# A fused decoder layer on one core: Softplus for the step sizes, a fourth pair of products on GpSimd, shared C rows, two norms in one set of small operations

## The edit

- `POOL_PAIRS` gets pair 2 (steps 4 and 5). Eight steps of sixteen have their C product on GpSimd.
- `c_rep` has one place for each value of `pair % 4` in use (0 and 2), and both halves of a group use the same rows: two loads a group instead of three.
- The step size was Relu, Abs, Exp(-z) and Ln(1+z) on ScalarE and an addition on GpSimd, with an early load of the function table that has Exp and Ln. It is one Softplus for each half, both in step 7, read from PSUM. The multiplication by h stays on GpSimd, now in steps 9 and 11 for both halves of the next group.
- The third norm's statistics are in step 4 of the next iteration, and its small GpSimd operations (add, power, two products) are joined with those of the second norm, on eight columns in place of four, in step 6. ScalarE's second normalisation goes from step 7 to step 8, its third from step 0 to step 9.
- The queue of DMA issues is put in another order, with one semaphore for each half.

```diff
-    POOL_PAIRS = (0, 4, 6)
+    POOL_PAIRS = (0, 2, 4, 6)
+    C_PLACES = sorted({pair % NQ for pair in POOL_PAIRS})
...
-        c_rep = sb("c_rep", [P, 2, R])
+        c_rep = sb("c_rep", [P, len(C_PLACES), R])
-        rstd = sb("rstd", [P, 3, 5, NP])
+        rstd = sb("rstd", [P, 4, 3, NP])
...
-            def load_c(i, group):
-                use = group * len(POOL_PAIRS) + i
-                wait(sp, cs_pool, (use - 1) * 2)
-                spread_states(c_rep[:, use % 2, :], NS + N4 * (POOL_PAIRS[i] % NQ), group, c_loaded[use % 2])
+            def load_c(place, group):
+                q = C_PLACES[place]
+                last = max(pair for pair in POOL_PAIRS if pair % NQ == q)
+                if group > 0:
+                    sp.wait_ge(cs_pool, (group - 1) * POOL_STEPS + products(2 * last + 2, True))
+                spread_states(c_rep[:, place, :], NS + N4 * q, group, c_loaded[place])
...
-                def softplus_in(c):
-                    src = work(f"dt{c}")
-                    A(dt[:, c, :], src, ACT.Relu)
-                    A(za[:, c, :], src, ACT.Abs).then_inc(bank_read[bank_of(f"dt{c}", k)], 1)
-                def decay(c):
-                    act.wait_ge(bank_read[bank_of(f"dt{c}", k)], read(f"dt{c}", k))
-                    A(za[:, c, :], za[:, c, :], ACT.Exp, scale=-1.0).then_inc(sp_step, 1)
-                def logarithm(c):
-                    act.wait_ge(sp_step, (k + 1) * 4 + 1 + 2 * c)
-                    A(za[:, c, :], za[:, c, :], ACT.Ln, bias=1.0).then_inc(sp_step, 1)
+                def step_sizes():
+                    wait(act, u_ready, (k + 1) * NH2)
+                    for c in range(NH2):
+                        wait(act, dt_stored[c], (k + 1) * 16)
+                        A(dt[:, c, :], work(f"dt{c}"), ACT.Softplus).then_inc(bank_read[bank_of(f"dt{c}", k)], 1)
...
-                        nc.scalar.preload_act_table_set("natural_log_exp_and_others")
-                    if m == 6:
-                        wait(act, u_ready, (k + 1) * NH2)
-                        wait(act, dt_stored, (k + 1) * NH2 * 16)
-                        softplus_in(0)
                     if m == 7:
-                        softplus_in(1)
-                        decay(0)
-                    if m == 9:
-                        logarithm(0)
-                    if m == 10:
-                        decay(1)
-                        logarithm(1)
+                        step_sizes()
...
-                    if m == 7:
+                    if m == 8:
                         normalise(1, k - 2, r[:, 1, :, :], x2, x2_ready)
...
-                    if "V" in kk and m == 0:
+                    if "V" in kk and m == 9:
                         third_norm(k - 3)
...
-                    if n == 13:
-                        third_norm()
+                def first_v(n):
+                    if n == 4:
+                        third_norm(k - 3)
...
                     if "T" in kk and n == 2:
-                        inverse_deviation(0, k - 1)
+                        first_norm()
                     if "U" in kk and n == 6:
-                        inverse_deviation(1, k - 2)
-                    if "S" in kk and n == 2:
-                        step_size(1, k)
-                    if "S" in kk and n == 3:
-                        step_input(1, k)
-                    if "A" in kk and n == 10:
-                        step_size(0, k + 1)
-                    if "A" in kk and n == 11:
+                        second_norm("V" in kk)
+                    if "A" in kk and n == 9:
                         step_input(0, k + 1)
-                    if "U" in kk and n == 12:
+                    if "A" in kk and n == 11:
+                        step_input(1, k + 1)
+                    if "U" in kk and n == 13:
                         add_ffn()
-                    if "U" in kk and n == 15:
-                        inverse_deviation(2, k - 2)
                     if "A" in kk and n == 15:
                         dbu_of(0, k + 1)
```

More of the change, by code:

```diff
@@ L157, in decoder_layer @@
         brows = sb("brows", [SSP, R], BF16)
-        mhalf = sb("mhalf", [P, NP])
+        mhalf = sb("mhalf", [P, 2, NP])
         maski = sb("maski", [P, S], I32)
@@ L187, in decoder_layer @@
         dt = sb("dt", [P, NH2, R])
-        za = sb("za", [P, NH2, R])
         u = sb("u", [P, NH2, R])
@@ L204, in decoder_layer @@
         mv = sb("mv", [P, 3, NP, 2])
-        rstd = sb("rstd", [P, 3, 5, NP])
-        eps = sb("eps", [P, NP])
-        zero = sb("zero", [P, NP])
+        rstd = sb("rstd", [P, 4, 3, NP])
+        eps = sb("eps", [P, 2, NP])
+        zero = sb("zero", [P, 2, NP])
         unused = sb("unused", [P, NP])
@@ L234, in decoder_layer @@
         kbd_loaded = sem("kbd_loaded")
-        bc_stored, dt_stored, u_stored = sem("bc_stored"), sem("dt_stored"), sem("u_stored")
+        bc_stored, dt_stored, u_stored = (sem("bc_stored"), [sem(f"dt_half{i}_stored") for i in range(NH2)],
+                                           [sem(f"u_half{i}_stored") for i in range(NH2)])
         b_loaded = [sem(f"b{q}_loaded") for q in range(NQ)]
-        c_loaded = [sem(f"c{i}_loaded") for i in range(2)]
+        c_loaded = [sem(f"c{i}_loaded") for i in C_PLACES]
         dt_loaded = [sem(f"dt_half{i}_loaded") for i in range(NH2)]
@@ L252, in decoder_layer @@
         tg_ready = sem("tg_ready")
-        sp_step = sem("sp_step")
         exp_ready = sem("exp_ready")
@@ L264, in decoder_layer @@
         ln_stats = [sem(f"ln{i}_stats") for i in range(3)]
-        dt_ready = sem("dt_ready")
         u_ready = sem("u_ready")
@@ L352, in _ @@
                         spread_states(b_rep[:, q, :], N4 * q, k, b_loaded[q])
+                    load_c(1, k)
                 if "A" in kk and k + 2 < G:
@@ L355, in _ @@
                     sp.dma_start(x_in[:, :, :], x_rows[k + 2]).then_inc(x_loaded, 16)
-                if "V" in kk:
-                    sp.wait_ge(o_ready, k - 2)
-                    sp.dma_start(out_rows[k - 3], o[:, :, :]).then_inc(stored, 16)
                 if "T" in kk:
@@ L368, in _ @@
                 if "S" in kk:
+                    wait(sp, exp_ready, k * STEPS * 2)
+                    sp.wait_ge(dt_stored[1], (k + 1) * 16)
+                    spread_channels(dt_rep, dt_rows, k, 1, dt_loaded)
+                    sp.wait_ge(u_stored[1], (k + 1) * 16)
+                    spread_channels(u_rep, u_rows, k, 1, u_loaded)
                     if "T" in kk:
@@ L371, in _ @@
                     sp.dma_start(x_res[:, :, :], x_rows[k]).then_inc(xres_loaded, 16)
[L373 to L383, removed]
                 if "A" in kk:
@@ L386, in _ @@
                     sp.dma_start(bc_rows[nxt], ssp[DTR:SSP, nxt, :]).then_inc(bc_stored, 16)
-                    sp.wait_ge(bc_stored, (k + 2) * 16)
+                if "V" in kk and k < G:
+                    sp.wait_ge(o_ready, k - 2)
+                    sp.dma_start(out_rows[k - 3], o[:, :, :]).then_inc(stored, 16)
+                if "A" in kk:
+                    for c in range(NH2):
+                        sp.wait_ge(bank_read[bank_of(f"dt{c}", k)], read(f"dt{c}", k))
+                        sp.dma_start(dt_rows[nxt, c], dt[:, c, :]).then_inc(dt_stored[c], 16)
+                    sp.wait_ge(u_ready, (k + 1) * NH2 + 1)
+                    sp.dma_start(u_rows[nxt, 0], u[:, 0, :]).then_inc(u_stored[0], 16)
+                    wait(sp, exp_ready, (k * STEPS + HALF) * 2)
+                    sp.wait_ge(dt_stored[0], (k + 2) * 16)
+                    spread_channels(dt_rep, dt_rows, k + 1, 0, dt_loaded)
+                    wait(sp, dbu_ready, k * STEPS + HALF + 2)
+                    sp.wait_ge(bc_stored, (k + 2) * 16)
+                    spread_states(b_rep[:, 0, :], 0, k + 1, b_loaded[0])
+                    sp.wait_ge(u_stored[0], (k + 2) * 16)
+                    spread_channels(u_rep, u_rows, k + 1, 0, u_loaded)
+                    sp.wait_ge(u_ready, (k + 1) * NH2 + 2)
+                    sp.dma_start(u_rows[nxt, 1], u[:, 1, :]).then_inc(u_stored[1], 16)
+                    wait(sp, dbu_ready, k * STEPS + HALF + 4)
+                    spread_states(b_rep[:, 1, :], N4, k + 1, b_loaded[1])
                     load_c(0, k + 1)
@@ L391, in _ @@
                     sp.dma_start(ctx_in[:, :, :], ctx_rows[k + 1]).then_inc(ctx_loaded, 16)
[L392 to L405, removed]
+                if "V" in kk and k >= G:
+                    sp.wait_ge(o_ready, k - 2)
+                    sp.dma_start(out_rows[k - 3], o[:, :, :]).then_inc(stored, 16)
             sp.wait_ge(stored, (G + 1) * 16)
@@ L704, in normalise @@
                 def normalise(w, group, src, dst, done):
-                    act.wait_ge(rstd_ready[w], group + 1)
+                    if w < 2:
+                        act.wait_ge(rstd_ready[w], group + 1)
+                    elif group < G - 3:
+                        act.wait_ge(rstd_ready[1], group + 2)
+                    else:
```

(79 more changed lines are left out.)

## The computation

```python
raw, gate = split(x @ W_in)                       # 256 channels each
h = silu(conv(raw) + conv_b)
ts, Bmat, C = split(h @ W_x, [64, 80])            # 16 states
dt = softplus(ts @ W_dt + b_dt)                   # the step sizes
dA = exp(dt[..., None] * A)
dBu = dt[..., None] * Bmat[:, :, None, :] * h[..., None]
state = dA * state + dBu                          # along the 64 positions
y = einsum('bhd,bd->bh', state, C)
x1 = layernorm(x + ((y + h * D) * silu(gate)) @ W_out)
x2 = layernorm(x1 + cross_attention(x1, ctx))
out = layernorm(x2 + tanh(x2 @ W_ffn + bias))
```

## The kernel as it stood

| what | value |
|---|---|
| time, median of 3 runs | 1211.76 us (1211.44 to 1215.53) |
| profiled execution: time / span | 1211.91 us / 1210.1 us |
| VectorE (DVE) busy | 1088.8 us, 90% |
| GpSimd (POOL) busy | 997.8 us, 82% |
| TensorE (PE) busy | 943.0 us, 78% |
| ScalarE (ACT) busy | 786.6 us, 65% |
| DMA | 138.38 MB, mean 114 GB/s |
| waits of VectorE, 500 to 640 us | 1.5 for ACT `th`, 1.4 and 0.9 for PE, 0.4 issue, 0.3 for POOL `dbu` |

### One profiled run, no edit

How to read it: one execution, slowest core, us unless ns; L and a number is a source line. 1 busy time by engine, 2 the same in 40 slices (tenths; PEclk the granted TensorE clock), 3 DMA queues, 4 the chain that set the end, 5 groups by cost and what they waited for, 6 DMA issues and landing times. The chain is left out here.

```text
span 1210.1 us, 18891 instructions
## 1 busy us (share of the span) xinstructions
PE 943.0 (78%) x6380; PEld 455.3 (38%) x6380; DVE 1088.8 (90%) x1530; ACT 786.6 (65%) x1307; POOL 997.8 (82%) x636
## 2 busy tenths in 40 slices
PE   4466688787878888797879878887887878777783
PEld 2212234344433444343434434443443344333342
DVE  3487899999999999999999999999999999999962
ACT  2454666758576675857677676767767685765643
POOL 2589798997979799797989889797989979798912
PEclk9778799888888989888998979889998888988897
DMA  4646564453646545464655535465653535465000
GB/s 98 139 107 155 117 150 123 101 122 83 142 116 159 123 104 127 98 135 100 160 122 133 121 93 127 92 161 119 154 125 100 123 83 136 116 150 121 1 18 19
DMA packets 124882, 138.38 MB, mean 114 GB/s; under 512 B 34449, under 2 KB 68722, under 8 KB 124786
## 3 DMA queue, kind: packets, MB, share of 16 engines
q1 hardware_dynamic: 124786, 137.17, 48.2%
HBM read 110.89 MB, written 22.02 MB: 110 GB/s over the span
## 5 line engine op out<-in xcount | busy, mean ns | idle before, releaser
L1208 POOL TENSOR_TENSOR dbu<-u_rep,b_rep 128x1024 f32<-128x1024 f32 x256 | 600.0, 2361 | 37.7 <-DMA u_rep<-u_rows 32.0
L1023 DVE TENSOR_TENSOR_SCAN st<-ps,dbu 128x512 f32<-128x512 f32 x512 | 594.2, 1205 | 23.1 <-POOL dbu L1208 19.4
L701 ACT ACTIVATE ps<-dt_rep,a_rep 128x504 f32<-128x504 f32 x512 | 343.2, 682 | 183.9 <-DVE st L1023 180.0
L1218 POOL TENSOR_TENSOR st<-st,c_rep 128x1024 f32<-128x1024 f32 x96 | 226.7, 2361 | 33.1 <-DVE st L1023 33.1
L512 PE MATMUL ps<-st,ysel 128*32 128x512 f32 x1024 | 165.3, 724 | 93.4 <-DVE st L1030 72.1
L1030 DVE TENSOR_TENSOR st<-st,ps 128x1024 f32<-128x1024 f32 x160 | 194.5, 1215 | 4.4 <-PE ps L631 2.6
L534 PE MATMUL ps<-xTp,w_conv 128*128 128x512 f32 x256 | 139.9, 676 | 0.0
L715 ACT ACTIVATE pr<-pr 128x1024 f32<-128x1024 f32 x64 | 67.5, 1055 | 95.5 <-DVE pr L999 95.5
L482 PE MATMUL ps<-ident,pr 128*128 128x128 f32 x512 | 83.6, 317 | 49.3 <-ACT pr L715 49.3
L631 PE MATMUL ps<-ssp,selc 96*128 96x512 f32 x160 | 85.9, 619 | 34.1 <-DVE st L1030 34.1
L482 PEld LDWEIGHTS ps<-ident,pr 128*128 128x128 f32 x512 | 68.4, 164 | 96.4 <-issue 95.6
(11 more groups left out here) (126 smaller groups left out, 1292.9 us busy)
## 6 DMA issues: line engine op xcount, KB each, us to landing
dt_rep<-dt_rows SPq DMA_DIRECT2D x128, 256.0 KB, 4.7
u_rep<-u_rows SPq DMA_DIRECT2D x128, 256.0 KB, 7.8
b_rep<-bc_rows SPq DMA_DIRECT2D x256, 64.0 KB, 4.5
c_rep<-bc_rows SPq DMA_DIRECT2D x192, 64.0 KB, 7.3
dt_rows<-dt SPq DMA_DIRECT2D x32, 256.0 KB, 2.3
u_rows<-u SPq DMA_DIRECT2D x32, 256.0 KB, 2.0
x_in<-in_x_dram SPq DMA_DIRECT2D x16, 256.0 KB, 4.3
ctx_in<-in_ctx_dram SPq DMA_DIRECT2D x16, 256.0 KB, 3.1
```

The lines of the kernel that those rows point to most:

```text
L701: A(batches(da[:, c, :])[:, :, 1:], batches(dt_rep[:, first + c, :])[:, :, 1:], ACT.Exp, scale=a_rep[:, first + c, q:q + 1]).then_inc(exp_ ...
L1023: V.tensor_tensor_scan(st[:, states(k, n), c * R:(c + 1) * R], da[:, c, :], dbu[:, (k * STEPS + n) % NDB, c * R:(c + 1) * R], 0.0, ALU.mul ...
L1208: Q.tensor_tensor(dbu[:, (group * STEPS + n) % NDB, :].rearrange("p (c r) -> p c r", c=2), u_rep[:, first:first + 2, :], b_rep[:, q, :].un ...
L1218: Q.tensor_tensor(both, both, c_rep[:, use % 2, :].unsqueeze(1).to_broadcast([P, 2, R]), ALU.mult).then_inc(cs_pool, 1)
```

## Measured

Run time went down by 2.6%.

The changed kernel took 1181.57 us (median of 4 runs, 1181.01 to 1182.75) against 1212.68 us of the kernel before on the same chip: ratio 0.974, 95% interval 0.972 to 0.976, or 31 us less.

A forecast was written before the change was run, and what follows sets the result against it. The prediction took VectorE to bound the steady stretch, with GpSimd second. Products freed (-38 us), crowding and dbu waits (+18) and a shorter start (-2) gave -22 us: 1190 us, between 1174 and 1208.

The forecast's parts named there:

- main term: On VectorE: the fourth pair takes two C products of each of 16 groups away, freeing 36 to 39 us.
- GpSimd's room: On GpSimd: 75.5 us of products come, 40.9 and about 8 us go, net some 27 us, for which it has room.
- The 56 us that it used to wait for the norms' statistics: GpSimd's waits of 56.1 us between 100 and 1140 are room for new work; the joint norm removes one per group.
- The scans' waits for dbu: Second half of a group: GpSimd's work (about 32 us) equals VectorE's, so some scans wait; within the 18 us with crowding.
- ScalarE's relief: On ScalarE: two activations of 0.6 us fewer per half, some 38 us in all, mostly idle time.
- ScalarE's crowding: Steps 8 and 9: short on VectorE, crowded on ScalarE; with the dbu waits about 1.1 us a group, 18 us.
- The second load of ScalarE's function table: On ScalarE: the 1283 ns load stays, expected directly behind Softplus, before step 8's exponentials, instead of in step 11.
- Start and end: At the kernel's start: shorter by 2 to 3 us, entered in the sum as -2; no term for the end.
- the losses: Crowding at steps 8 and 9 and dbu waits together: about 1.1 us a group, 18 us.

## Afterwards

### Why the prediction was right, and which of its terms were not

**The main cause.** The fourth pair takes 32 products of 1.215 us, 38.9 us, off VectorE, which sets the time in every steady group. VectorE's busy time fell by 37.1 us, from 1088.8 to 1051.7, its idle time rose by 8.0 us, and the span fell by 29.1 us. With this one pair put back on VectorE and all else of the change kept, the kernel took 1215.2 us, no less than before (1212.0 on that chip): the whole gain hangs on the pair. The forecast had this as its main term, on the right engine: 36 to 39 us freed.

**What made the pair possible.** The prediction did not name it. The fourth pair put alone into the kernel before made it 9.3% slower, 1325.8 us, as GpSimd waited 119 us (from 100 to 1100 us) at step 4 for the C row of the new pair. The load of this row stood in the in-order DMA queue behind the loads of dt and u for the second half, which follow the u of step 3, and the product started some 9 us after the load was issued. With the C rows shared by both halves of a group and loaded earlier, and nothing else of the change, the kernel took 1190.3 us, 1.7% less than before, where the whole change takes 2.6% less. Sharing the rows and loading them earlier were not run apart; that the late load is what GpSimd waited for is read from the trace. Softplus, the joint norms and the new order of the other DMA issues are worth about 0.9%, 9 us, together, and only with the pair in place; which of them brings this was not run one by one. A steady group takes the same with and without them (68.3 and 68.2 us): the 9 us are at the start, at the end and in the first and last groups.

**GpSimd's room: right.** Net 27 us more work was forecast; its busy time rose by 24.8 us. It fitted, and without Softplus and the joint norms it fits too: in the kernel with only the pair and the shared C rows GpSimd has 1070.5 us of work, 90% of its span, and VectorE waited 4.8 us for its dbu. The 56 us that it used to wait for the norms' statistics were slack, as forecast.

**The scans' waits for dbu: wrong.** The scans' waits for GpSimd's product of u and B (dbu) were expected to grow, since GpSimd and VectorE have equal work in the second half of a group. From 100 to 1100 us they fell from 10.2 to 1.5 us. GpSimd comes into that half ahead: when the scan of step 8 starts at 547.92 us, GpSimd is about to end (548.42) the operand of step 10. And its waits for the norms' statistics, 54.0 us in this stretch before, are 0.3.

**ScalarE's relief: miscounted, without effect.** The forecast has two activations fewer per half, 38 us. It is three (Relu, Abs, Exp and Ln became one Softplus; 96 instructions fewer), and ScalarE's busy time fell by 49.2 us. It was put down as idle time, so the sum doesn't hang on it.

**ScalarE's crowding: the place was right, the price was wrong.** The second load of ScalarE's function table does stand directly behind Softplus, steps 8 and 9 are crowded, and the scan of step 10 waits 1.58 us and that of step 9 0.43 us in each group, 26.8 us in all where the forecast had 18 for this and dbu together. But these 26.8 us were not a price that could be had back: with the third normalisation moved from step 9 to step 11 the wait of step 10 fell to 0.44 us and the kernel took 1181.2 us, and with Relu in place of Softplus, which leaves the softplus out and needs no table loads in the steady stretch, 1181.4 us, against 1181.6. The wait only covered another one.

**The wait behind it is TensorE's clock.** When ScalarE's gap closes, VectorE waits for the scores of step 13 and the C row of step 10 instead. In the kernel with the moved normalisation TensorE's granted clock was at 1.00 (2.4 GHz) before its idle times of 2.0 us in step 8 and of 0.8 and 1.2 us in steps 11 and 12; behind them, and behind a further 2.3 us without work in step 8, it was at 0.50 (1.2 GHz). The sums, transposes and kT matmuls of steps 12 and 13 then take 4.15 us in place of 2.51. With those idle times filled by matmuls of no use, on top of the moved normalisation, the kernel took 1155.3 us. So of the 36 to 39 us that were looked for, 31 came, and 24 to 26 more were to be had behind the clock. The filling was not run without the moved normalisation, nor in the kernel before, which has such low-clock stretches too (mean granted clock 0.878), so it isn't shown that they belong to this change. The Trainium skill, page "TensorE: Matmul & The Clock Gate", section "HAM oscillation — how this bites in real kernels", says that a wait for data between two blocks of matmuls can send the array back to the low rate so that every next block starts cold; this case agrees in kind: a granted clock of 0.50 behind the idle times of step 8 and of steps 11 and 12, and 1.00 there once they were filled. But it isn't every block here: in the changed kernel the low stretch at step 12 is there only in every second group.

**Start and end.** The first scan starts 2.2 us earlier (forecast 2 to 3), and the part behind the last scan is 1.2 us longer, which the forecast left out.

**The sum.** Forecast -38 + 18 - 2 = -22 us, measured -31 (29 in the profiled spans). VectorE's 37 us came as forecast; the losses were put at 18 us and came to 8 net. The forecast was right in its main term and lucky in the losses: the crowding cost more than the 18 us, but part of its 26.8 us stood in the place of other waits, those for dbu (10.2 to 1.5 us) and for the residual's matmul (6.4 to 1.8 us). In the steady stretch a group got 1.4 us shorter (69.7 to 68.3), where 2.4 us were freed; that is 22 of the 28 us by which the stretch of the scans shrank, and the rest came in the first and last groups.

### What to carry to other kernels

Moving work from the bottleneck engine to a slower one pays by what it takes off the bottleneck, here 31 of 39 us, if the slower engine has slack; an in-order engine's waits for its own inputs can be part of that slack, as the 54 us for the norms' statistics were. Before giving it one more operand, look at where the load of it stands in the in-order DMA queue and when it is first needed: with one C row loaded too late the kernel took 114 us longer than before, and 135 us longer than with shared rows loaded earlier. And before repairing the largest wait in a trace, ask what ends next behind it: two repairs that each shortened the visible wait left the time where it was (1181.2 and 1181.4 us against 1181.6), until TensorE, which is nobody's bottleneck by busy time, was kept from falling to its low clock.

### What the runs showed of the hardware

- TensorE's low clock can set the time of a kernel bound by VectorE: 23 extra matmuls a group of 0.21 us each, without use, made it 24 to 26 us faster and raised the mean granted clock from 0.882 to 0.938.
- Kernels with unlike work settled on the same period. The kernel before with the pair and shared C rows, the one with the moved third normalisation and the one without table loads took 68.2 to 68.3 us a group, the changed kernel mostly 67.6 and 69.0 in turn (mean 68.3); in it the low-clock stretch at step 12 is there in one group and absent in the next. With the gaps filled it is 66.0 us. That the clock's falls keep the kernels at this period is an inference from these numbers; only the filling was tried.
- A switch of the function table cost the 1283 ns of the load and nothing more that shows: the exponential ends at 541.85 us, the load starts at 541.86 and Softplus at 543.16. The Trainium skill, page "ScalarE: Activation LUTs", section "What ACT_TABLE_LOAD costs", adds a drain of about 1380 ns to each switch; no run here shows it, and the measurement decides.
- The power operation on GpSimd took 1.01 us on four columns and 1.64 us on eight (additions, subtractions and products 0.20 us on either), so joining two norms saved 0.4 us of it and three small operations, about 1 us a group.
